# Moving two buffer fills to GpSimd, a table load and two waits in a delta-rule and mixture-of-experts block

**Trace summary.** The page is one execution under the profiler, slowest core; times in us unless marked ns, Lnnn a source line. Parts: engine busy times, 40 slices in busy tenths (PEclk is TensorE's granted clock), DMA queues, the critical chain, the costliest instruction groups (busy, mean ns, idle before and its releaser), DMA issues.

```text
span 1383.9 us, 43710 instructions
## 1 busy us (share of the span) xinstructions
PE 1220.9 (88%) x15920; PEld 904.1 (65%) x15920; DVE 1056.1 (76%) x2139; ACT 916.8 (66%) x2341; POOL 544.8 (39%) x820
## 2 busy tenths in 40 slices
PE   2446599999999999999999999999999999999987
PEld 1123357677686858667686868667686857677766
DVE  4264869879797979878797979878797979886431
ACT  2245376867687776857687776857677776866643
POOL 0403124344544444344544444344444444344123
PEclk9997799999999999999999999999999999999989
DMA  4001101010101001010101001010101001010100
GB/s 161 0 1 23 26 21 29 21 36 12 30 21 35 19 21 36 21 39 12 30 23 33 19 21 36 21 38 12 29 22 36 19 21 36 21 29 14 36 8 9
DMA packets 76351, 37.34 MB, mean 27 GB/s; under 512 B 38496, under 2 KB 71264, under 8 KB 75872
## 3 DMA queue, kind: packets, MB, share of 16 engines
q1 hardware_dynamic: 76128, 34.41, 9.5%
HBM read 25.47 MB, written 8.91 MB: 25 GB/s over the span
## 4 chain that ended last, share of the span: by engine, by line
PE 64%; DVE 13%; issue 11%; ACT 7%; POOL 4%; DVEq 0%; DMA 0%; ACTq 0%; POOLq 0%; SPq 0%
PE ps_prep L483 9%; PE ps_f L609 8%; PE ps_f L610 8%; PE ps_f L444 6%; PE ps_f L446 5%; PE ps_f L445 5%; PE ps_f L614 3%; DVE cv L912 3%; PE ps_b L500 3%; DVE X L950 2%; PE ps_a L516 2%; PE ps_w L526 2%; DVE tmp L948 2%; PE ps_prep L478 2%; POOL G L1139 2%
## 5 line engine op out<-in xcount | busy, mean ns | idle before, releaser
L444 PE MATMUL ps_f<-x2T_high,w_low 128*128 128x512 f32 (+1 forms) x496 | 239.6, 483 | 28.7 <-DVE x2T_low L1047 16.1
L1052 DVE TENSOR_TENSOR hid<-silu,ps_f 128x512 f32<-128x512 f32 x240 | 164.1, 684 | 115.8 <-ACT silu L791 70.7
L785 ACT ACTIVATE wsum<-ps_f,mixw 128x128 f32<-128x128 f32 x576 | 168.1, 366 | 55.3 <-PE ps_f L610 47.9
L609 PE MATMUL ps_f<-w_all,hid 128*128 128x128 f32 x1024 | 200.3, 277 | 2.4 <-DVE hid L1052 2.0
L791 ACT ACTIVATE silu<-ps_f 128x512 f32<-128x512 f32 x240 | 141.2, 595 | 90.9 <-DVE hid L1052 46.2
L950 DVE TENSOR_TENSOR X<-X,tmp 128x960 f32<-128x960 f32 (+14 forms) x240 | 192.7, 803 | 10.2 <-issue 5.6
L610 PE MATMUL ps_f<-w_all,hid 128*128 128x128 f32 x1024 | 199.0, 276 | 0.0
L445 PE MATMUL ps_f<-x2T_low,w_high 128*128 128x512 f32 (+1 forms) x496 | 197.5, 398 | 0.0
L446 PE MATMUL ps_f<-x2T_high,w_high 128*128 128x512 f32 (+1 forms) x496 | 197.2, 398 | 0.0
L1155 POOL TENSOR_TENSOR UF<-Uh 128x128 f32<-128x128 f32 x64 | 31.6, 494 | 413.5 <-ACT Uh L738 413.5
L948 DVE TENSOR_TENSOR tmp<-G,X 128x960 f32<-128x960 f32 (+14 forms) x240 | 178.4, 743 | 20.6 <-POOL G L1139 13.2
(11 more groups left out here) (128 smaller groups left out, 2317.2 us busy)
## 6 DMA issues: line engine op xcount, KB each, us to landing
UX<-u_rows SPq DMA_DIRECT2D x256, 64.0 KB, 2.0
xin<-in_x SPq DMA_DIRECT2D x16, 256.0 KB, 2.8
u_rows<-UF SPq DMA_DIRECT2D x64, 64.0 KB, 2.1
out_y<-x SPq DMA_DIRECT2D x16, 256.0 KB, 2.5
hid<-in_split SPq DMA_DIRECT2D x1, 1925.0 KB, 12.9
w_all<-in_weights SPq DMA_DIRECT2D x1, 1352.5 KB, 7.8
c_all<-in_consts SPq DMA_DIRECT2D x1, 859.0 KB, 4.4
u_rows<-KTb SPq DMA_DIRECT2D x2, 256.0 KB, 9.5
```

The lines of the kernel that those rows point to most:

```text
L444: pe.matmul(o, lhs[1], rhs[0], start=True, stop=False)
L609: pe.matmul(o, hid[:, e, cols], wdown[:, e, :], start=e % 4 == 0, stop=False, skip_group_check=True)
L785: ins = act.activation(wsum[:, j % 2, e, :], bank[:, (e % 4) * D:(e % 4 + 1) * D], ACT.Copy, scale=mixw[:, j, e:e + 1])
L1052: dve.tensor_tensor(hid[:, k, :], silu[:, k % 2, :], bank[:, :], ALU.mult).then_inc(ffn_dve, 1)
```

**Timings so far.**

| | before |
|---|---|
| time, median of 3 runs | 1387.65 us (1384.79 to 1389.31) |
| the profiled execution's own time | 1385.67 us |
| its span in the profile | 1383.9 us |
| TensorE busy | 1220.9 us, 88% |
| VectorE busy | 1056.1 us, 76% |
| ScalarE busy | 916.8 us, 66% |
| GpSimd busy | 544.8 us, 39% |
| mean granted clock of TensorE | 0.976 |

**Task.**

```python
x = x + attn(_layernorm(x))
x = x + ffn(_layernorm(x))

# attn: projections, causal convolution of 4 taps, unit keys and queries, recurrence over chunks
k = short_conv(x @ Wk.T + bk, conv_k)
q = short_conv(x @ Wq.T + bq, conv_q)
v = short_conv(x @ Wv.T + bv, conv_v)
beta = sigmoid(x @ Wbeta.T + bbeta)
v = silu(v); k = k / (norm(k) + 1e-06); q = q / (norm(q) + 1e-06)
b = beta * k; v = beta * v
# per chunk, from the states W_t and W_avg
T = tril(Bi @ KiT, k=-1)
Ui = inv(eye + T) @ (Vi - Bi @ W_t)
W_new = W_t + KiT @ Ui
O_i = Qi @ W_avg * a + Qi @ W_t * c + T_mat * (Qi @ KiT) @ Ui
# ffn: 8 experts of 176 (2 per token), and a shared one of 352
```

**Modification.** VectorE no longer fills KTb and KX with zeroes: GpSimd does, before its first wait, and raises a new semaphore `wiped`. The transfers of the zero rows wait for `wiped` instead of `cleared`. ScalarE takes a square root of one column of eps into a scratch column as its first instruction, then waits for `wiped`. Its wait for the zeroed rows moves from the first split to the first copy into KTb. In conv 0 each product waits for its own input.

```diff
--- before.py
+++ after.py
@@ -227,6 +227,7 @@
         wgu = [w.rearrange("p (k x d) -> p k x d", k=FB, x=2) for w in wgu]
         wout_s = wout
         half_bbeta = sb("half_bbeta", 1)
+        warm = sb("warm", 1)
         eps = sb("eps", 2)
 
 
@@ -298,6 +299,7 @@
         u_out = [sem(f"u_out{k}") for k in range(2)]
         ux_in = [sem(f"ux_in{k}") for k in range(2)]
         zeroed = sem("zeroed")
+        wiped = sem("wiped")
         u_rows = nc.dram_tensor("u_rows", (2, P, PAD), F32).ap()
         split_in, w_high_in, weights_split = sem("split_in"), sem("w_high_in"), sem("weights_split")
         ready, cleared, passed = sem("ready"), sem("cleared"), sem("passed")
@@ -373,7 +375,7 @@
             sp.dma_start(w_all[:, :], weights).then_inc(weight_in, 16)
             sp.dma_start(whole[:, SPLIT["wproj"]:], split[:, SPLIT["wproj"]:]).then_inc(split_in, 16)
 
-            sp.wait_ge(cleared, 1)
+            sp.wait_ge(wiped, 1)
             for k in range(2):
                 sp.dma_start(u_rows[k], KTb[:, k].rearrange("p b t -> p (b t)")).then_inc(zeroed, 16)
 
@@ -650,13 +652,14 @@
         def _(act):
             prime(act, "act")
             act.wait_ge(cleared, 1)
+            act.activation(warm[:, :], eps[:, 0:1], ACT.Sqrt)
+            act.wait_ge(wiped, 1)
 
             def split(part):
 
                 if part == 0:
                     act.wait_ge(const_in, 16)
                     act.wait_ge(weight_in, 32)
-                    act.wait_ge(zeroed, 32)
                     act.mul(half_bbeta[:, :], bproj[:, 3:4], 0.5).then_inc(ready, 1)
                     act.wait_ge(ready, 2)
                 else:
@@ -723,6 +726,8 @@
                 ins.then_inc(blocks_sb, 1)
 
             def keys(n, j):
+                if j == 0 and isinstance(n.t, int) and n.t + n.c == 0:
+                    act.wait_ge(zeroed, 32)
                 act.wait_ge(k_ps, done(n.at(NJ, j)))
                 act.wait_ge(z_ps, done(n.at(NJ, j - 2)))
                 for b in range(GB):
@@ -834,8 +839,6 @@
             dve.memset(eps[:, 1:2], EPS_RMS)
             dve.memset(pre[:, :, :, :], 0.0)
             dve.memset(silu[:, 1, :], 0.0)
-            dve.memset(KTb[:, :, :, :], 0.0)
-            dve.memset(KX[:, :, :, :, :], 0.0)
             dve.memset(score[:, :, :], -1.0)
             dve.memset(want[:, :, :], -1.0).then_inc(cleared, 1)
             dve.wait_ge(cleared, 1)
@@ -900,12 +903,12 @@
 
                 if j == 0:
                     dve.wait_ge(gram_done, done(n.at(SRC, -1)))
-                    dve.wait_ge(prep_act, emptied(n, 3))
                 prep_chain.start(n, 3 + 3 * j)
                 for x_ in range(3):
                     taps = pre[:, x_, :, j:j + TOK]
                     w = convw[:, x_, j:j + 1]
                     if j == 0:
+                        dve.wait_ge(prep_act, emptied(n, 1 + x_))
                         ins = dve.tensor_scalar(cv[:, x_], taps, w, None, ALU.mult)
                     else:
                         prep_chain.wait(3 + 3 * (j - 1) + x_ + 1)
@@ -1101,6 +1104,8 @@
         @block.gpsimd
         def _(pool):
             prime(pool, "pool")
+            pool.memset(KX[:, :, :, :, :], 0.0)
+            pool.memset(KTb[:, :, :, :], 0.0).then_inc(wiped, 1)
             pool.wait_ge(const_in, 16)
             pool.wait_ge(weight_in, 32)
             prep_chain = Chain(pool, p_prep, 3)
```

**After the run.** The kernel needs nearly the same time, 0.38% less.

The changed kernel took 1381.91 us (median of 6 runs, 1380.62 to 1384.17), the kernel before 1387.84 us beside it (6 runs, 1384.79 to 1389.39). The ratio is 0.9962, with a 95% interval of 0.9948 to 0.9975: 5.9 us less, or 3.5 to 7.2 us by the interval (0.25% and 0.52% of 1387.84).

What follows compares the result with a forecast made beforehand. The prediction held that at the start only the zero rows' transfer held the first step, a serial chain, back. Moving the wait (6.8 us) and the convolution's waits (0.8) sum to 7.6 us of 1387.65: 1380.0 us, range 1375.5 to 1384.0.

Steps and rivals of the forecast that it cites:

- The first transposes: Start of the first step: with ScalarE's wait moved, TensorE's first transpose at about 10.9 us instead of 17.73, 6.8 us less.
- The fills on GpSimd and the early table load: First step: VectorE loses two memsets, variance about 2 us earlier, table load no longer behind it; xn before 10 us.
- The zeroing: Start of the kernel: GpSimd's zeroing is hidden as long as it ends by 10 us.
- The convolution: First step: waiting per input leaves one product behind the last input, about 0.8 us less; later steps gain nothing.
- What the first step gains: The first step is a serial chain; its gain, 7.6 us in sum, moves all later steps.
- TensorE's clock: Between 105 and 175 us, granted only 0.71 and 0.69; work moving against that dip may gain or lose a few microseconds.
- The other side: Zero rows' earlier transfer slows the weights, dip grows: time unchanged or slower, about 1389 us; chances 0.10 same, 0.03 slower.

Runs made afterwards that it cites:

- the kernel without the fills: The kernel before, with only ScalarE's wait for the zeroed rows moved to the first copy into KTb: 1383.46 us, ratio 0.9969.
- the kernel with the earliest start: The changed kernel, with GpSimd's first sum (xb) held until VectorE's product with rmsw and half_bbeta are done: 1381.52 us, ratio 0.9956.

**Why the prediction was right, and which term of it was too large.**

The change made the kernel faster, by 5.9 us of 1387.84 (3.5 to 7.2 us by the interval). The main cause is one wait. In the kernel before, ScalarE stood idle for 6.86 us, until 17.32 us, waiting for DRAM rows to be zeroed, before it began the split that lets TensorE's first transpose start. That wait moved alone, in the kernel before, makes it 4.6 us faster (1383.46 us against 1388.10, ratio 0.9969, 0.9955 to 0.9984), and the changed kernel with that wait put back takes 1387.37 us, no different from before (ratio 0.9995, 0.9981 to 1.0009). The forecast was 1380.0 us, within 1375.5 to 1384.0; the measured 1381.91 us lies in it, though the 7.6 us that were forecast are a little more than the interval of the gain allows.

- **The first transposes were forecast 6.8 us earlier, at about 10.9 us. They came 5.98 us earlier, at 11.75 us: this term was too large.** The sum took VectorE's product with rmsw as short (it took 0.28 us alone before). But the weights that it waited for also released GpSimd's sum into xb, 0.03 us later, and the product took 1.20 us, until just after that sum ended. With GpSimd's sum held until the product was done, it took 0.29 us and the first transpose started at 10.65 us. The trace of before held the warning: the four instructions of xn, beside GpSimd's same sum, took 1.61 us, and 1.11 to 1.12 us elsewhere. The Trainium skill, in "SBUF — State Buffer", section "Who interferes with whom", says that VectorE and GpSimd share one pair of ports as an exclusive lock, and that a tensor_scalar of VectorE in one of its two-port modes is fully blocked while GpSimd holds it; no run here shows which mode the product had. The traces agree with a block rather than an even slowdown: the product ended at 11.54 us, 0.08 us after GpSimd's sum at 11.46, and with that sum held, VectorE's w_low began in the middle of it and still took 0.54 of its usual 0.69 us behind the sum's end. The same section of the Trainium skill gives the lock to whoever issues first; here VectorE's start is recorded 0.03 us ahead and it was VectorE that took longer, so records this close don't show who took the lock.
- **The fills on GpSimd and the early table load were forecast to have the earlier work ready by 10 us.** They did: xn ended at 8.5 us. They are worth nothing while the wait for the zero rows stands, since xn then waited over 9 us. With the wait gone they are worth 0.86 us at the first transpose (12.61 us without them, 11.75 us with them). With GpSimd's sum held as well it starts at 10.65 us, 1.96 us before 12.61; but of that 0.19 us is the weights' earlier landing, and the kernel without the fills had the same sum beside its xn (1.43 us for 1.12). How the gain divides between the fills and the table load is not shown.
- **The zeroing was forecast to stay hidden.** It did: GpSimd filled the two buffers by 3.0 us. That the transfer of zero rows went out 3.5 us earlier changed nothing at its end: the wait for it, where it stood, ended at 17.32 and 17.45 us, as the transfer stands behind one of 1925 KB of weights, which was issued at 2.99 us and landed 12.9 us later, near 15.9 us. The Trainium skill, in "DMA: Bandwidth & Descriptors", section "Queues, rings and completion order", says that each transfer engine consumes its descriptors in ring order, and the traces agree with it: the zero rows' time to landing rose from 9.5 to 12.9 us as their issue moved up.
- **The convolution was forecast at 0.8 us in the first step and nothing later.** The multiply-adds start 0.87 us earlier than the first transpose alone explains (6.85 less 5.98), and 0.73 us reached the second step with the wait for the zero rows back in place. In the later steps VectorE never sat idle ahead of one of the three products, so their inputs were there before it arrived.
- **What the first step gains was forecast to move all later steps.** 6.84 us arrived at the second step. The end kept 5.9 us of it by the medians, 7.6 us having been forecast. Of the 1.7 us that are missing, 0.8 us never arose, because of VectorE's product; the rest is no more than these runs resolve, since 6.84 us lies within the interval of 3.5 to 7.2 us. In the single pair of traces the lead shrinks from 6.8 to 1.7 us, the one of before having run at a mean clock of 0.976 and the other at 0.969. With GpSimd's sum held, the kernel led by 7.9 us in the second step and still by 8.5 us in the last one. Read alone, the first pair would have told a wrong story.

- **TensorE's clock was forecast to blur the time by a few microseconds, as a dip between 105 and 175 us.** The blur is real: the mean granted clock was 0.968 to 0.976 in 25 runs of the kernel before, and their times 5.9 us apart. The dip is not what it seemed. The clock column reads 1.00 ahead of it, but a matmul of 512 columns takes 0.63 us there, and 0.39 to 0.40 us where full clock is on record, so TensorE ran at the lower level before it. A loss of 0.5 to 1.5 us to the clock by the earlier start remains possible and is not shown.

The other side, an end no sooner than before by way of slower weights and a deeper dip, did not come about. ScalarE had its weights at 10.32 us, when GpSimd had them at 10.45 us before. The clock from 95 to 180 us was lower in the changed kernel's trace (0.66 for 0.74), but 0.72 in the kernel with the earliest start.

**What to carry to other kernels.**

A first step that is one serial chain gives on what a wait takes from it (here 6.84 of 6.85 us arrived at the second step); so ask of each wait ahead of the first matmul which item first needs the thing, and put it there. When a wait goes, list all engines that the next event releases at once, VectorE and GpSimd above all, since they can block each other there. Take a difference of half a per cent from the medians of many runs and the place where it arises from the traces, not the other way round. And check a clock column against the duration of a matmul of known size: where no clock is on record, it can read as full.

**What the runs showed of the hardware.**

- VectorE's 128x128 tensor_scalar took 0.28 to 0.29 us alone and 1.20 us beside a 128x512 sum of GpSimd of 1.09 us, in both kernels where they met; a 128x512 difference of two tiles took 0.69 us alone and 1.18 us when it began in the middle of such a sum.
- A fill of 128x1024 floats has a row of 0.95 us on GpSimd and of 0.91 us on VectorE; two of them started 0.89 us apart on GpSimd and 1.07 us on VectorE.
- TensorE ran at 1.2 of its 2.4 GHz from the start in all five traces (0.63 us for a matmul of 512 columns, 0.39 to 0.40 us at full clock), while it was busy for 35 to 41 us of the first 100. It first rose to full clock at 93 to 98 us in the three kernels that start early and at 102 to 106 us in the other two, and went back to half for parts of the stretch up to 180 us. The clock on record reads 1.00 before that first rise.
- Short drops after 250 us fall in different places from one trace to the next (0.95 between 605 and 640 us in four traces and 1.00 in the fifth, 0.95 between 770 and 805 us in one alone).
